# Key-value sums through x instead of through value rows

### What does this kernel compute?

```python
xn = _layernorm(x, axis=-1)
x = x + gnn(xn, src, dst, ...) + mix(xn[None], w_qkv, w_proj, b_proj)[0]
x = x + ffn(_layernorm(x, axis=-1)[None], w_gate, w_up, w_down)[0]

# mix: H = 8 heads of D = 64, over all 1250 rows
qkv = x @ w_qkv
...
qf = jax.nn.elu(q) + 1.0
kf = jax.nn.elu(k) + 1.0
kv = jnp.einsum('bhnd,bhne->bhde', kf, v)
z = jnp.einsum('bhnd,bhd->bhn', qf, kf.sum(axis=2))
out = jnp.einsum('bhnd,bhde->bhne', qf, kv) / (z[..., None] + EPS)
...
return y @ w_proj + b_proj
```

### What was edited?

The value rows are no longer computed. The product of x (normalised, by rows) and the key features is added up over the tiles in four PSUM banks, in three passes of high and low parts; ScalarE and GpSimd split the rows of x, ScalarE and VectorE the key features, and GpSimd sums the key features. The last tile's product stands behind the first query product. The finished 512x512 matrix is split (ScalarE, VectorE) and multiplied with the value weights behind the fourth query product. All of x is loaded ahead of the value weights, the low part of those is made later, four of the eleven weight pieces are summed in the query stage (there with one unit on ScalarE and two on VectorE), and the splits of the projection and neighbour weights move into the query stage.

```diff
@@ -424,13 +435,16 @@
                 sp.dma_start(raw_w[:, blk % 2], W_BLOCKS[blk].rearrange("(k p) n -> p k n", p=P)
                              ).then_inc(raw_in[blk % 2], 16)
 
-            load_x(0)
-            for blk in (K_, V_):
+            def load_first(blk):
                 rows = W_BLOCKS[blk].rearrange("(k p) n -> p k n", p=P)
                 for k in range(KC):
                     sp.dma_start(raw_w[:, blk, k], rows[:, k]).then_inc(first_in[blk][k], 16)
+
+            load_x(0)
+            load_first(K_)
             for g in range(1, len(X_LOADS)):
                 load_x(g)
+            load_first(V_)
             sp.dma_start(bp_bc[:, :], b_proj.partition_broadcast(P)).then_inc(bias_in, 16)
             sp.dma_start(edge_i[:, 0, :], src.rearrange("(m e) -> m e", e=UNIT)).then_inc(edge_in, 16)
             sp.dma_start(edge_i[:, 1, :], dst.rearrange("(m e) -> m e", e=UNIT)).then_inc(edge_in, 16)
@@ -442,8 +456,11 @@
                     sp.dma_start(piece[:, p % 3, n], ffn_weight(PIECE * p + n)).then_inc(piece_in[p % 3], 16)
 
             for blk in range(2, 6):
+                if blk == 3:
+                    for p in range(3):
+                        load_piece(p)
                 if blk == 4:
-                    for p in range(6):
+                    for p in range(3, 6):
                         load_piece(p)
                 if blk == 5:
...
@@ -524,10 +540,26 @@
                       allow_small_or_imprecise_dtypes=True).then_inc(consts, 1)
             pool.memset(ones_f[:, :], 1.0).then_inc(ones_set, 1)
 
-            for k in range(KC):
-                pool.wait_ge(kv_high, KC + k + 1)
-                pool.tensor_tensor(w_of(V_, 1)[:, k, :], raw_w[:, V_, k], w_of(V_, 0)[:, k, :].bitcast(F32),
-                                   ALU.subtract).then_inc(v_low, 1)
+            def value_low():
+                for k in range(KC):
+                    pool.wait_ge(kv_high, KC + k + 1)
+                    pool.tensor_tensor(w_of(V_, 1)[:, k, :], raw_w[:, V_, k], w_of(V_, 0)[:, k, :].bitcast(F32),
+                                       ALU.subtract).then_inc(v_low, 1)
+
+            def rows_low(i):
+                r = ROWS[i]
+                pool.wait_ge(xh_ready, i + 1)
+                pool.tensor_tensor(xr[1][0:r, i % XR], xn[0:r, i % 2], xr[0][0:r, i % XR].bitcast(F32),
+                                   ALU.subtract).then_inc(xl_ready, 1)
+
+            def key_sum(i):
+                r = ROWS[i]
+                pool.wait_ge(kf_ready, i + 1)
+                if i == 0:
...
@@ -536,14 +568,22 @@
                                               w_of(blk, 0)[:, k, :].bitcast(F32), ALU.subtract)
                 last.then_inc(w_ready, 1)
 
-            w_low(Q_)
-
-            pool.wait_ge(bias_in, 16)
             for i in range(NT):
+                rows_low(i)
+                if i >= 2:
+                    key_sum(i - 2)
+                if i == 3:
+                    value_low()
+                if i == 5:
+                    w_low(Q_)
+                if i == 0:
+                    pool.wait_ge(bias_in, 16)
                 pool.wait_ge(xn_ready, i + 1)
                 pool.tensor_tensor(x_sb[0:ROWS[i], i, :], x_sb[0:ROWS[i], i, :], bp_bc[0:ROWS[i], :],
                                    ALU.add).then_inc(xb_ready, 1)
-            pool.wait_ge(acc_done, NT)
+            key_sum(NT - 2)
+            key_sum(NT - 1)
+            pool.wait_ge(block_done, KC)
             pool.memset(kvb[:, :, :], 0.0).then_inc(kv_zero, 1)
             w_low(PROJ_)
...
-                if i == 0:
-                    act.wait_ge(consts, 2)
+                act.wait_ge(xn_ready, i + 1)
+                if i >= XR:
+                    act.wait_ge(acc_done, i - XR + 1)
+                act.activation(xr[0][0:r, i % XR], xn[0:r, i % 2], ACT.Copy).then_inc(xh_ready, 1)
+
+            def key_high(i):
+                r = ROWS[i]
+                act.wait_ge(kf_ready, i + 1)
                 if i >= 2:
                     act.wait_ge(acc_done, i - 1)
-                act.activation(vx[0:r, i % 2, :, 0:P],
-                               ps[0:r, V_BANK + i % 2, :].rearrange("p (h n) -> p h n", h=KC),
-                               ACT.Copy).then_inc(v_ready, 1)
+                act.activation(kx[0][0:r, i % 2], kf[0:r, i % 2], ACT.Copy).then_inc(kh_ready, 1)
...
             std(2)
             for s in range(2, NT + 2):
                 if s < NT:
+                    rows_high(s)
                     high_T(s, t_done, xnT, th_ready)
-                if s == 4:
+                if s == 3:
+                    first_high(V_)
+                if s == 5:
                     w_high(Q_)
                 k_exp(s - 2)
-                v_copy(s - 2)
-                abs_sums(s - 2)
-            w_high(PROJ_)
-            w_high(NEIGH_)
+                if s - 2 < ROW_PIECES:
+                    abs_sums(s - 2)
+                key_high(s - 2)
+            for k in range(KC):
+                act.wait_ge(block_done, k + 1)
+                act.activation(gram[0][:, k, :], ps[:, GRAM_BANK + k, :], ACT.Copy).then_inc(gh_ready, 1)
 
             for s in range(NT + YT_LAG):
...
-                if s == 2:
-                    abs_sums(PIECES - 1)
+                if s in QUERY_PIECES:
+                    abs_sums(QUERY_PIECES[s])
+                if s == KV_AT + 2:
+                    w_high(PROJ_)
+                if s == KV_AT + 5:
+                    w_high(NEIGH_)
...
                 if i >= 2:
                     dve.wait_ge(t_done, i - 1)
+                    dve.wait_ge(xl_ready, i - 1)
...
                 if i >= 2:
-                    dve.wait_ge(acc_done, i - 1)
+                    dve.wait_ge(k_summed, i - 1)
+                    dve.wait_ge(kl_ready, i - 1)
                 dve.scalar_tensor_tensor(out=kf[0:r, i % 2], in0=ps[0:r, K_BANK + i % 2, :], scalar=0.0,
                                          in1=ex[0:r, i % 2], op0=ALU.max, op1=ALU.add).then_inc(kf_ready, 1)
+
+            def key_low(i):
+                r = ROWS[i]
+                dve.wait_ge(kh_ready, i + 1)
+                dve.tensor_tensor(kx[1][0:r, i % 2], kf[0:r, i % 2], kx[0][0:r, i % 2].bitcast(F32),
+                                  ALU.subtract).then_inc(kl_ready, 1)
 
...
             for s in range(2, NT + 2):
+                if s >= 3:
+                    key_low(s - 3)
                 if s < NT:
                     low_T(s, th_ready, xnT, xnT_ready)
+                k_feature(s - 2)
                 if s + 2 < NT:
                     layer_norm(s + 2)
-                k_feature(s - 2)
-                abs_sums(s - 2)
+                if s - 2 < ROW_PIECES:
+                    abs_sums(s - 2)
                 if s == 5:
                     edge_parts()
                 if s == NT:
                     edge_columns()
                     window_units()
                 if s == NT + 1:
+                    key_low(NT - 1)
                     window_rounds()
 
-            dve.wait_ge(acc_done, NT)
-            dve.wait_ge(kv_zero, 1)
-            acc = ps[:, ACC_BANK:ACC_BANK + 2, :].rearrange("p b (h n) -> p (b h) n", h=2)
-            for h in range(2):
-                part = slice(HEAD * h, HEAD * h + HEAD)
-                dve.tensor_copy(kvb[part, :, part], acc[part, :, part])
-                dve.tensor_copy(kvb[part, :, P + h:P + h + 1], acc[part, :, P:P + 1]).then_inc(kvb_ready, 1)
+            for k in range(KC):
+                dve.wait_ge(gh_ready, k + 1)
+                dve.tensor_tensor(gram[1][:, k, :], ps[:, GRAM_BANK + k, :], gram[0][:, k, :].bitcast(F32),
+                                  ALU.subtract).then_inc(gl_ready, 1)
+
...
             for s in range(NT + MIX_LAG):
                 if s < CH * KC:
+                    if s == KV_AT + 1:
+                        key_values()
                     q_feature(s)
-                    if s == 2:
-                        abs_sums(PIECES - 1)
-                    if s == 4:
+                    if s in QUERY_PIECES:
+                        abs_sums(QUERY_PIECES[s])
+                    if s == WORDS_AT:
                         scales()
                 if s == WORDS_AT:
                     windows_out()
...
-                pe.wait_ge(v_ready, i + 1)
+                pe.wait_ge(xl_ready, i + 1)
+                pe.wait_ge(kl_ready, i + 1)
+                for k in range(KC):
+                    for n, (ql, qr) in enumerate(PASSES):
+                        last = pe.matmul(ps[:, GRAM_BANK + k, :], xr[ql][0:r, i % XR, k * P:(k + 1) * P], kx[qr][0:r, i % 2, :],
+                                         start=(i == 0 and n == 0), stop=(i == NT - 1 and n == 2), skip_group_check=True)
+                    if i == NT - 1:
+                        last.then_inc(block_done, 1)
+                if i < NT - 1:
+                    last.then_inc(acc_done, 1)
+
+            def key_value_products():
+                pe.wait_ge(gl_ready, KC)
```

(123 more changed lines are left out.)

### What does the profiler show before the change?

The page is one execution under the profiler, slowest core; times in us unless marked ns, Lnnn a source line. Parts: engine busy times, 40 slices in busy tenths (PEclk is TensorE's granted clock), DMA queues, the critical chain, the costliest instruction groups (busy, mean ns, idle before and its releaser), DMA issues.

```text
span 486.4 us, 9576 instructions
## 1 busy us (share of the span) xinstructions
PE 458.8 (94%) x2748; PEld 389.7 (80%) x2748; DVE 398.0 (82%) x967; ACT 326.3 (67%) x783; POOL 179.1 (37%) x173
## 2 busy tenths in 40 slices
PE   3999999999899799999999999989999999999993
PEld 2788788789776477778887888878999999999983
DVE  5858645476888788896887888789999999999986
ACT  5286465613357868877888885368877887778761
POOL 3319300800400000000000000006899999999993
PEclk9999999999999999999999999999999999999997
DMA  8976332200023422332222211211011111100005
GB/s 309 355 252 216 94 104 64 86 1 2 7 89 100 132 58 79 96 98 67 67 67 73 89 51 34 77 34 55 2 32 34 32 34 33 34 11 3 0 10 203
DMA packets 34026, 38.75 MB, mean 80 GB/s; under 512 B 2350, under 2 KB 23246, under 8 KB 33968
## 3 DMA queue, kind: packets, MB, share of 16 engines
q1 hardware_dynamic: 33696, 37.69, 24.7%
q10 hardware_dynamic: 272, 0.36, 0.2%
HBM read 31.16 MB, written 6.89 MB: 78 GB/s over the span
## 4 chain that ended last, share of the span: by engine, by line
PE 70%; DVE 15%; issue 5%; ACT 5%; DVEq 2%; DMA 1%; SPq 1%
PE ps L1332 25%; PE ps L1624 20%; PE ps L1640 10%; PE ps L1428 5%; PE ps L1552 4%; DVE key_hot L1088 2%; DMA x_sb<-in_x 1%; PE ps L1348 1%; DVE lo_hot L1084 1%; PE ps L1322 1%; PE ps L1484 1%; DVE stats L899 1%; PE ps L1419 1%; DVE xn L912 1%; DVE x_sb L1216 1%
## 5 line engine op out<-in xcount | busy, mean ns | idle before, releaser
L568 POOL TENSOR_TENSOR up_s<-gate_s,up_s 128x512 f32<-128x512 f32 (+2 forms) x33 | 36.1, 1095 | 198.9 <-DVE up_s L1260 198.9
L1624 PE MATMUL ps<-xnT_h,t_w 128*128 128x384 f32 (+2 forms) x264 | 94.1, 357 | 1.2 <-DVE gate_s L1260 0.9
L1624 PE MATMUL ps<-xnT_l,t_w 128*128 128x384 f32 (+2 forms) x264 | 92.8, 352 | 0.0
L577 POOL TENSOR_TENSOR accT<-down_s,accT 128x512 f32<-128x512 f32 (+2 forms) x62 | 68.1, 1100 | 9.9 <-ACT down_s L819 8.8
L1084 DVE TENSOR_TENSOR lo_hot<-iota,edge 125x256 f16<-125x256 f16 x122 | 51.3, 421 | 22.8 <-PE ps L1428 14.0
L1332 PE MATMUL ps<-w_h,xnT_h 128*128 128x512 f32 (+1 forms) x160 | 66.3, 414 | 2.8 <-ACT ps L755 2.2
L1260 DVE SCALAR_TENSOR_TENSOR gate_s<-ps,sc,gate_s 128x512 f32<-128x512 f32 (+2 forms) x99 | 63.7, 644 | 1.1 <-ACT gate_s L819 0.5
L1332 PE MATMUL ps<-w_l,xnT_h 128*128 128x512 f32 (+1 forms) x160 | 63.7, 398 | 0.0
L1260 DVE SCALAR_TENSOR_TENSOR up_s<-ps,sc,up_s 128x512 f32<-128x512 f32 (+2 forms) x99 | 63.6, 642 | 0.0
L1332 PE MATMUL ps<-w_h,xnT_l 128*128 128x512 f32 (+1 forms) x160 | 63.3, 396 | 0.0
L1088 DVE TENSOR_SCALAR key_hot<-iota,edge 125x320 f16<-125x320 f16 x244 | 62.2, 297 | 0.1
(11 more groups left out here) (165 smaller groups left out, 1022.0 us busy)
## 6 DMA issues: line engine op xcount, KB each, us to landing
piece<-in_L_ffn_w_gate SPq DMA_DIRECT2D x11, 256.0 KB, 3.9
piece<-in_L_ffn_w_up SPq DMA_DIRECT2D x11, 256.0 KB, 3.7
piece<-in_L_ffn_w_down SPq DMA_DIRECT2D x11, 256.0 KB, 3.8
raw_f<-in_L_ffn_w_gate SPq DMA_DIRECT2D x11, 256.0 KB, 2.8
raw_f<-in_L_ffn_w_up SPq DMA_DIRECT2D x11, 256.0 KB, 2.9
ternary_gate_up<-t_out SPq DMA_DIRECT2D x22, 128.0 KB, 2.9
raw_f<-in_L_ffn_w_down SPq DMA_DIRECT2D x11, 256.0 KB, 3.1
tb_w<-ternary_gate_up SPq DMA_DIRECT2D x11, 256.0 KB, 2.8
```

What stands on the lines that cost most here:

```text
L568: pool.tensor_tensor(up_s[:, full_of(t) % 3, 0:w], gate_s[:, full_of(t) % 2, 0:w], up_s[:, full_of(t) % 3, 0:w], ALU.mult).then_inc(hid_re ...
L577: pool.tensor_tensor(acc_rows(t, slot), down_s[:, (add_turn(t, slot) - 1) % 3, 0:c1 - c0], acc_rows(t, slot), ALU.add).then_inc(added, 1)
L1624: last = pe.matmul(group_rows(t, slot), t_w[:, j % 3, part, n, :], xnT[q][:, n, c0:c1], start=(q == 0), stop=(q == 1))
```

### How long did it take before?

| | before |
|---|---|
| time, median of 3 runs | 488.35 us |
| time of the profiled execution | 488.25 us |
| its span | 486.4 us |
| TensorE matmuls, busy | 458.8 us (94%) |
| VectorE, busy | 398.0 us (82%) |
| ScalarE, busy | 326.3 us (67%) |
| GpSimd, busy | 179.1 us (37%) |
| mean granted TensorE clock | 0.994 |
| chain that ended last: TensorE / VectorE / ScalarE | 70% / 15% / 5% |

### Did it help?

The changed kernel takes 512.51 us, the median of four runs (511.82 to 513.35); the kernel before took 488.31 us beside it. The ratio is 1.05 with a 95% interval of 1.0488 to 1.0512: slower by 24.2 us. The profiled execution took 511.82 us, its span is 510.0 us.

What follows compares the result with a forecast made beforehand. TensorE's own order was taken to bound the row and query stages, except where it waits for a feature chain. About 12 us lost, less 6 of work, less about 2 of waits, was given as 3.7 us slower: 492.0 us, 486 to 498.

Steps and rivals of the forecast that it cites:

- The sum: Row and query stages: about 12 us lost, less 6 of work, less about 2 of waits, 3.7 us slower.
- TensorE's work falls by about 6 us: Row and query stages: some 10 us of passes removed beyond those that cancel, say 4 us of value-weight passes added.
- the upper bound (0.145 us each): The 48 added passes of 128 columns: at most 0.145 us each, likelier half of it, say 4 us.
- The value rows of the first two tiles filled the gap, 5.6 us are pushed behind it: Start of row stage: TensorE loses 5.6 us of filler work, which now falls behind the gap.
- The first product on key features starts near 28 us: Row stage: the product waits for eight absolute sums and two splits, starting about 28 us, 3 us later.
- The edge list costs TensorE about 3 us: VectorE's row-stage list: the next features' low part queues behind the edge list, so TensorE waits some 3 us.
- With GpSimd's new sums beside it: Row stage: GpSimd's new sums named alongside the edge-list wait of some 3 us, with no size of their own.
- Small waits at the query stage, 1 us: Query stage: small waits cost 1 us, counted in the about 12 us lost.
- About 2 us of waits fall away: Place not named: about 2 us of waits vanish, subtracted from the about 12 us lost.

### Why was the prediction wrong?

The forecast was 492.0 us (486 to 498) against a measured 512.5: the direction was right, the loss more than six times too small. The main cause of the outcome is that TensorE starves in the row stage. The changed kernel has no value rows to run there, its product of x and key features needs two more splits for each tile, and GpSimd's and VectorE's lists put these splits behind work that could wait. With the same work in another order in these lists, the fifth query product started 15.5 us earlier (102.5 and not 118.0 us). GpSimd's list has the most of it: with VectorE's edge list alone spread over the tiles the product started 3.4 us earlier, and with GpSimd's list reordered as well a further 12.1. With the low part of the projection weights put forward as well, the kernel took 500.5 us: 12.0 of the 24.2 us belong to the order of the lists. (These kernels also load some weight pieces earlier, which was not tried alone.)

The fifth query product, near the end of the changed stages, starts 21.9 us later than before. Where TensorE's time went up to there can be read off the two traces:

- The first product on key features starts 7.9 us later (32.88 and not 24.96).
- Behind it TensorE waits 8.3 us for the low part of the features; the kernel before waited 1.6 us in the same stretch. That is 6.7 us.
- Two products run at a granted clock of 0.50, the lower level of 1.2 GHz, after TensorE had stood idle (all twelve passes of the first, about nine of the second): 5.46 and 4.75 us and not 2.77 each, 4.7 us.
- There is 2.5 us more work behind that start. All in all the work falls by 3.1 us: about 9.4 us of f32 products go (about 0.94 us a tile), 6.3 us with the value weights come. But 5.6 us of value rows used to be done ahead of the start, so behind it there is 5.6 less 3.1 us more.

The four make 21.8 us. They say where the time stood, not what each would give back: with needless passes in the first gap that kept the clock up, the first product took 2.6 us less and the time did not fall (512.97 us).

Point by point:

- *The sum.* Its terms as written give 12.6 us lost, less 8: 4.6 us and not 3.7. Beside 24.2 us this changes nothing.
- *TensorE's work falls by about 6 us.* It fell by 3.1 us. The passes with the value weights were put at 4 us and took 6.3 us; the price of eight f32 passes, offered as the upper bound (0.145 us each), was nearer than its half.
- *The value rows of the first two tiles filled the gap, 5.6 us are pushed behind it.* Right in kind: TensorE now waits 11.3 us there for the low part of the first key features, and 1.4 us before the change.
- *The first product on key features starts near 28 us.* It started at 32.88. This is the first step that failed: the forecast followed ScalarE and VectorE and left GpSimd's list out. There the split of the rows of tile 1 stood behind a bias addition that waited for its load until 16.81 us, and VectorE's normalisation of tile 3 and all the statistics behind it waited for that split. With the additions two tiles later the product started at 26.54 us, so that the part of the path which the forecast did follow was about right, and the kernel took 506.4 us, 6.1 us less.
- *The edge list costs TensorE about 3 us.* The wait was 6.5 us. Between two low parts of key features VectorE was held for 12.7 us, 8.0 of them by the edge list and most of the rest by its work for the tiles, and TensorE had 6.2 us of work in that time. Spreading the list gave 3.5 us (509.0 us) and not more, since TensorE then waited 4.45 us behind GpSimd's low part of the value weights, made without a pause (5.7 us in that kernel).
- *"With GpSimd's new sums beside it"* was all that the forecast gave to GpSimd, and it put no price on it. This is the term that was mis-sized most. With the additions two tiles later and the edge list spread, the kernel took 503.6 us, 9.0 us less; with GpSimd's weight blocks and additions kept out of the way of its row splits as well, the fifth query product started 15.5 us earlier.
- *The clock* was not in the sum at all. It is part of where the time stood (4.7 us); at the first gap, with the lists as they were, it was not on the path.
- *Small waits at the query stage, 1 us.* From the fifth query product to the end the changed kernel takes 1.7 us longer.
- *About 2 us of waits fall away.* Nothing in the traces shows them.

Rival explanations: that the added work itself sets the row stage is ruled out for 15.5 us of it, since the same work in another order was done that much earlier. What remains of the 24.2 us, 12.3 us, is not settled by a run of its own. At the fifth query product the kernel of 500.5 us is 7.3 us behind the kernel before (103.43 and about 96.1); the traces put there the 2.5 us of work, a first product that starts 2.9 us later (27.88), and its twelve passes at the lower clock (4.64 us and not 2.77). But starting this product 2.0 us earlier, by moving a split ahead of the absolute sums on ScalarE, gave only 1.0 us there and 0.4 us at the end, so these do not simply add. The rest, some 5 us, is lost behind it. There TensorE waits 3.6 us once, while two small operations of VectorE take 2.50 us beside two of GpSimd's moved additions. Whether a better place for that work would win it back was not tried.

### What carries over to other kernels?

Before taking a piece of work away from the bounding engine, see what it hid: work that needs nothing but inputs fills gaps, and its replacement, which waits for features, cannot. When an operation of a little-used engine is put into a chain, read that engine's whole list as carefully as the busy one's: here GpSimd was busy 41% of the span, but all of the time from 38.3 to 48.0 us, and the order of its list and VectorE's, with no work taken away, made half of the loss. And when work is moved out of one stage, look at whom it holds up in the next.

### What did the runs show of the hardware?

One operation of VectorE on a 128x512 tile in SBUF, which takes 0.42 us elsewhere in the same trace, took 11.94 us while GpSimd made ten additions on SBUF tiles without a pause (12.29 us for the ten); with a wait between the additions it took 0.42 us at the same place. Two operations on ten elements took 2.50 us beside two additions, and 0.25 us in the kernel before, where GpSimd was idle at that point. In the changed kernel the low part of the key features, whose two inputs both lie in SBUF, took 1.30 us on average (nine full tiles, 11.7 us), the like operation with one input in PSUM 0.69 us; in a kernel in which GpSimd stood idle beside it, the first low part of the key features took 0.69 us too. The Trainium skill, SBUF — State Buffer, section "Who interferes with whom", says that GpSimd shares a pair of ports with VectorE, that operations of VectorE with two inputs in SBUF contend for it, and a tensor_scalar (the operation of 11.94 us is one) can, and that whoever issues first holds it for the whole instruction while the other is blocked. The traces agree in kind. But an operation was held here over many GpSimd instructions, not over one: in the kernel before, where GpSimd made eight additions in 10.62 us, five of VectorE's operations on the edge list took 1.28 to 1.38 us each and so got in between; beside ten additions at 1.23 us each the one operation did not. What decides between the two is not shown.

In the changed kernel the granted clock was at its lower level after TensorE had stood idle for 11.3 us (0.50 from 32.88 to 38.3 us) and for 6.5 us (0.50 from 62.24 to 66.0 us). That this can cost nothing where TensorE waits again a few microseconds later was shown by the kernel with needless passes (512.97 us beside 512.51).
